# Expert tiles with down two steps behind their transposes, four banks for up, a 24-tile loop body; context in one fp32 matmul, first norm on ScalarE

## The chip, the cores and the metric

The kernel runs on one core of a Trainium2 chip. The metric is the device time of one launch in microseconds (us). TensorE multiplies (PE in the profile, PEld for its weight loads), VectorE (DVE), ScalarE (ACT) and GpSimd (POOL) compute, and SyncE (SP) issues transfers. Each of the five runs its own list of instructions in order and waits on semaphores for the others.

## The reference

The input `x` is 16 batches of 128 x 256 and `ctx` has the same shape. Weights and shapes are cut to what matters:

```python
x = x + xattn(layernorm(x), ctx)
x = x + ffn(layernorm(x))

def xattn(i1, ctx):                       # per batch, 128 x 256
    theta = theta_w @ ctx + theta_b       # 64 x 256
    phi   = phi_w @ i1 + phi_b            # 64 x 256
    p = softmax(theta.T @ phi)            # 256 x 256
    t = (p @ (g_w @ i1 + g_b).T).T        # 64 x 256
    h = relu((t - mean(t)) * rsqrt(var(t) + eps) * gamma + beta)
    return out_w @ h + out_b + ctx

def ffn(x):                               # 2048 tokens of 256
    scores = softmax(x @ Wg.T)            # 16 experts
    # the best 2 of 4 groups, in them the best 4 experts
    y = sum over the 4 experts of score * W2 @ (silu(W1 x) * (W3 x))   # inner size 176
    z = Ws2 @ (silu(Ws1 x) * (Ws3 x))     # shared, inner size 352
    return y + z
```

## The kernel before

**Stages.** After the loads, an attention pipeline runs 21 steps `s`; in step `s` tile `b = s - lag` of 16 (one batch, 128 x 256) passes the part of the chain with that lag. Every engine has a function `step` that lists its parts in a fixed order, so an engine runs the parts of about five tiles interleaved. Then come 22 shared units (two for each of 11 tiles), the expert tiles, the last 10 shared units, and the sums of the routed rows and the output. GpSimd scatters the normalised rows of a tile into its experts' regions, four indirect DMAs (`scatter`) a tile, 11 steps behind the tile; in the attention pipeline these fall into steps 11 to 20 and go on into the shared units.

**Products in halves.** Most operands of matmuls are split into a high and a low f16 part, and three products are summed: theta takes `ctx16` (high by ScalarE in `context_high`, low by GpSimd in `context_low`), phi and g take `xn16` (high by ScalarE in `normalised_high`, low by GpSimd in `normalised_low`) from `xn`, the first layernorm, which VectorE writes in `normalise`. The softmax scores are an fp32 matmul already.

**The two inverse roots.** In step `s` GpSimd computes 1/sqrt(var + eps) twice: for the latent norm of tile `s-3` (`latent_rstd`: `vpos`, then `trs`, from VectorE's `vneg`, for VectorE's `latent_out`), and for the second layernorm of tile `s-4` (`rstd2`: `v`, then `r`, from VectorE's `mv`, for VectorE's `normalise2`). VectorE also makes the low parts of the weights meanwhile (`weights_low`, L949, one in a step).

**Expert tiles.** 80 tiles of 128 gathered rows. For one tile, TensorE multiplies its transposed rows with W1 and W3 (`up`, 6 matmuls of 352 columns into a bank of `U`); ScalarE computes silu (`gate`), VectorE the product (`hidden`), ScalarE its high f16 part (`hidden_high`), VectorE the low (`hidden_low`); TensorE transposes the parts (`transpose_hidden`, 3 matmuls), VectorE copies them to SBUF (`hT`, L1264), TensorE multiplies with W2 (`down`, 5 matmuls), ScalarE scales the result by the token's score (L577), GpSimd scatters it to DRAM (`place_tile`, L1382). SyncE loads the next rows with a transposing DMA, ScalarE issues a small DMA for the scores and places (`load_pair`).

In step `s` TensorE does transposes of tile `s-3`, up of tile `s-1`, down of tile `s-3`. VectorE does the copy `hT` of `s-3`, `hidden_low` of `s-2`, `hidden` of `s-1`. `expert_pipeline` writes 8 steps out, then a hardware loop whose body holds 8 steps (9 turns, L344 on TensorE), then 3 steps for the rest. The place of each tile's weights is read from a table into registers, four at a time (L354), for steps 0 and 4 of the body; at the body's start the registers of the four tiles before are read again.

Of the kernel before, what the change touches and what calls it, by code (L numbers as in the profile page):

```python
# [22 lines left out]
ALU = mybir.AluOpType  # L23
# [46 lines left out]
def build(nc, x, ctx_in, params, halves, w_in, out):  # L70
# [4 lines left out]
    with ExitStack() as stack:  # L75
# [50 lines left out]
        ctx16 = sb("ctx16", [P, 2, 2, T], F16)  # L126
# [3 lines left out]
        r1 = sb("r1", [P, B])  # L130
        xn = sb("xn", [P, 2, T])
# [14 lines left out]
        vneg = sb("vneg", [P, 2])  # L146
        vpos = sb("vpos", [P, 2])
        trs = sb("trs", [P, 2])
# [4 lines left out]
        mv2 = sb("mv2", [P, 2, 2])  # L153
        v2 = sb("v2", [P, 2])
        r2 = sb("r2", [P, 2])
# [75 lines left out]
        def pair(m):  # L231
# [15 lines left out]
                 "chi_ready clo_ready hrlo_ready xc_ready th_mm ph_mm thph_ready g_mm g_ready s_mm max_ready "  # L247
                 "p_ready pt_mm pt_ready rs_ready t_mm tx_ready ts_done ta_done tmv_ready st_mm gmv_done vneg_ready "
                 "v_done trs_ready hc_done hpre_ready ht_mm hr_ready o_mm xr_ready st2_done mv2_ready v2_done "
                 "r2_ready xn2_ready hi_ready lo_ready xt_mm xt_ready l_mm lg_ready wh_ready wl_ready "  # L250
# [17 lines left out]
        LAG = {"hlo_ready": 3, "hT_ready": 3}  # L268
        RS = {n: [sem(f"ex_{n}{m}") for m in range(RING)] for n in LAG}

        def ring_count(name, t, rel=None):

            if isinstance(t, int):
                return 16 * (t // RING + 1) + (16 if t % RING >= RING - LAG[name] else 0)
            m = rel % RING
            return 4 * (t - m) + 16 + (16 if m >= RING - LAG[name] else 0)
# [59 lines left out]
        BODY = MR  # L336
        assert (NT - 2 * RING) % BODY == 0 and BODY % MR == 0 and NT % MR == 0 and 2 * RING == MR

        def expert_pipeline(eng, step, lags=3):


            for s in range(2 * RING):
                step(s, s, None)
            with eng.Fori(2 * RING, NT - BODY + 1, BODY) as i:  # L344
                for v in range(BODY):
# [27 lines left out]
        U, H, Y = [TP, GP], [SP_, PT], [TS, HO]  # L373
# [76 lines left out]
        def _(act):  # L450
# [8 lines left out]
            def theta_phi(b, u):  # L459
# [4 lines left out]
                A(th[:, j, :], TP[0:L, 0:T], ACT.Identity, bias=c("thb", L), scale=1 / WS)  # L464
# [29 lines left out]
            def normalised_high(b, u):  # L494
                act.wait_ge(S["xn_ready"], b + 1)
                wait(act, S["g_mm"], b - 1)
                wait(act, S["ph_mm"], b - 1)
                A(xn16[:, u % 2, 0, :], xn[:, u % 2, :], ACT.Copy).then_inc(S["xhi_ready"], 1)

            def context_high(b, u):  # L500
                if isinstance(b, int) and b in (0, 4):
                    act.wait_ge(ctx_in_s[b // 4], 16)
                wait(act, S["th_mm"], b - 1)
                A(ctx16[:, u % 2, 0, :], ctx_all[:, span(b * T, T)], ACT.Copy).then_inc(S["chi_ready"], 1)
# [9 lines left out]
            def step(s, v):  # L514

                tile(s, v, 2, exps)
                tile(s, v, 0, context_high)
# [5 lines left out]
                tile(s, v, 0, normalised_high)  # L523
# [3 lines left out]
            def gate(G, n, j):  # L527
                act.wait_ge(G["up_mm"], n + 1)
                A(silu[:, j, :], U[j][:, 0:NF], ACT.Silu, scale=1 / WS).then_inc(G["silu_ready"], 1)  # L529
# [6 lines left out]
            def sstep(b, u, first, last):  # L536
                n = 2 * b + u
                if shared(n, 0, first, last):
                    gate(SH, n, u)
# [16 lines left out]
            def load_pair(step_v):  # L556
# [3 lines left out]
                act.dma_start(meta[:, 2 * m:2 * m + 2], at[:, 0:2]).then_inc(meta_in[m % RING], 16)  # L560

            def estep(s, step_v, r):
                v = step_v % RING
                k = (v + 1) % 2
                if has(s, 1):
                    gate(EX, s - 1, k)
# [4 lines left out]
                if has(s, 3):  # L571
                    t = s - 3
                    m = (step_v - 3) % YR
                    wait(act, y_out[m], 4 * (t - m))
                    act.wait_ge(meta_in[m], 4 * (t - m) + 16)
                    act.wait_ge(EX["dn_mm"], t + 1)
                    A(y_sb[:, m, :], Y[k][:, 0:T], ACT.Copy, scale=pair((step_v - 3) % MR)[0]).then_inc(EX["y_ready"], 1)  # L577
                if has(s, 0):
                    load_pair(step_v)
# [4 lines left out]
            expert_pipeline(act, estep)  # L584
# [4 lines left out]
        def _(pe):  # L589
# [189 lines left out]
            def estep(s, step_v, r):  # L779
# [5 lines left out]
                k = (v + 1) % 2  # L785
# [5 lines left out]
                if r is not None and step_v == 0 or r is None and s == NT:  # L791
                    weights.load(s - 4, step_v - 4)
                if has(s, 0) and step_v % 4 == 0:
                    weights.load(s, step_v)
                if has(s, 3):
                    ready("hlo_ready", 3)
                    transpose_hidden(EX["ht_mm"], k)
                if has(s, 1):
                    m = (step_v - 1) % MR
                    pe.wait_ge(xt_in[m], 2 * (s - 1 - m) + 16)  # L800
                    wait(pe, EX["h_ready"], s - 2)
                    up(EX["up_mm"], k, lambda q: xT[:, m, q, :], weights.of[step_v - 1])
                if has(s, 3):
                    ready("hT_ready", 3)
                    if r is None and s >= NT:
                        pe.wait_ge(EX["y_ready"], s - 4)
                    down(EX["dn_mm"], k, Y[k], weights.of[step_v - 3], start=True, stop=True)

            expert_pipeline(pe, estep)
# [5 lines left out]
        def _(dve):  # L815
# [17 lines left out]
            for name, lag in LAG.items():  # L833
                for m in range(RING - lag, RING):
                    dve.sem_inc(RS[name][m], 16)
# [7 lines left out]

            def normalise(b, u):
                j = u % 2
                if isinstance(b, int) and b in R1_WAITS:
                    dve.wait_ge(S["r1_done"], R1_WAITS[b])
                wait(dve, S["xlo_ready"], b - 1)
                V.tensor_scalar(xn[:, j, :], x_all[:, span(b * T, T)], mv1[:, span(b, 1), 0:1].rearrange("p a c -> p (a c)"),
                                r1[:, span(b, 1)], ALU.subtract, ALU.mult).then_inc(S["xn_ready"], 1)  # L850
# [49 lines left out]
            def latent_var(b, u):  # L900
                j = u % 2
                dve.wait_ge(S["gmv_done"], b + 1)
                wait(dve, S["trs_ready"], b - 1)
                V.scalar_tensor_tensor(vneg[:, j:j + 1], gmv[:, j, 0:1], gmv[:, j, 0:1], gmv[:, j, 1:2],
                                       ALU.mult, ALU.subtract).then_inc(S["vneg_ready"], 1)
# [5 lines left out]
            def latent_out(b, u):  # L911
                j = u % 2
                dve.wait_ge(S["hc_done"], b + 1)
                dve.wait_ge(S["trs_ready"], b + 1)
                wait(dve, S["ht_mm"], b - 1)
                V.scalar_tensor_tensor(hpre[:, j, :], tx[:, j, :], trs[:, j:j + 1], c("beta"), ALU.mult, ALU.add).then_inc(S["hpre_ready"], 1)
# [540 lines left out]
```

## Time and profile before

| | us |
|---|---|
| median of 3 runs (lowest, highest) | 428.65 (428.34, 429.24) |
| profiled execution | 428.87 |
| its span in the trace | 426.7 |
| from the first expert up (248.44) in the loop to the last (380.67) | 132.2 |
| attention steps 4 to 20, first `low` to the first shared unit | 38.9 to 182 |

Times in the rows below are from the start of the span; 2.17 us of the profiled execution lie outside it.

### The profile page before, as it was taken

How to read it: one execution, taken by the hardware profiler on the slowest of the kernel's cores; microseconds unless marked ns; L12 is line 12 of the kernel's file. 1: busy time of each engine (PE TensorE's matmuls, PEld its weight loads, DVE VectorE, ACT ScalarE, POOL GpSimd, SP SyncE). 2: the span in 40 equal slices, each digit the busy share in tenths (PEclk: the TensorE clock that was granted, in tenths of full speed). 3: DMA queues.
4: the chain of work that ended last, by engine and by line, in shares of the span. 5: the costliest groups of instructions: out<-in, count | busy, mean ns of one | idle time of the engine just before them, and what ended most of it. 6: DMA issues, size and time to landing. Idle time of an engine off the chain costs nothing.

```text
span 426.7 us, 9907 instructions
## 1 busy us (share of the span) xinstructions
PE 329.8 (77%) x2379; PEld 231.2 (54%) x2380; DVE 276.5 (65%) x976; ACT 209.5 (49%) x553; POOL 235.4 (55%) x284
## 2 busy tenths in 40 slices
PE   0699988996698874168897798998898889897720
PEld 0476755664466653035565566676676667664410
DVE  4558878886797689447554455655565556553696
ACT  1446666555545442344554455655565565554410
POOL 2556675568888888874552154645554554552000
PEclk9998598556555555569999999999999999999985
DMA  8812131223333333423722888865555565414994
GB/s 285 291 49 71 58 116 62 61 88 114 114 114 114 114 115 119 152 98 126 250 83 81 97 136 164 147 133 131 145 134 122 127 152 140 109 23 135 348 352 149
DMA packets 82055, 57.79 MB, mean 135 GB/s; under 512 B 58858, under 2 KB 75501, under 8 KB 82032
## 3 DMA queue, kind: packets, MB, share of 16 engines
q1 hardware_dynamic: 63600, 39.60, 34.3%
q0 software_dynamic: 6912, 17.84, 12.1%
q10 hardware_dynamic: 11520, 0.09, 2.4%
q8 instruction: 9, 0.15, 0.2%
q14 instruction: 14, 0.11, 0.1%
HBM read 24.58 MB, written 24.53 MB: 115 GB/s over the span
## 4 chain that ended last, share of the span: by engine, by line
PE 44%; POOL 22%; DVE 11%; issue 10%; DMA 7%; SPq 2%; ACT 2%; DVEq 0%; POOLq 0%; ACTq 0%
PE bank L716 20%; PE bank L731 12%; POOL slot_rows L1355 8%; DVE x_all L1279 4%; POOL v L1332 3%; POOL r L1334 3%; DMA x_all<-x_dram 3%; PE bank L722 2%; PE bank L624 2%; POOL x_all L1314 2%; DMA w<-ranked 2%; POOL rows_all L1342 2%; PE bank L643 2%; PE bank L598 2%; POOL trs L1326 2%
## 5 line engine op out<-in xcount | busy, mean ns | idle before, releaser
L1382 POOL DMA_INDIRECT ranked<-ctx_all x80 | 78.8, 985 | 79.9 <-ACT ctx_all L577 45.9
L716 PE MATMUL bank<-w,ctx_all 128*128 x480 | 84.7, 313 | 3.2 <-DMA ctx_all<-slot_rows 3.0
L731 PE MATMUL bank<-w,hT 128*128 (+3 forms) x560 | 80.1, 275 | 1.2 <-DVE hT L1264 1.2
L1355 POOL DMA_INDIRECT slot_rows<-rows_all,slot_k x64 | 64.6, 1009 | 28.4 <-PE bank L716 15.6
L1146 DVE SCALAR_TENSOR_TENSOR hid<-bank,silu 128x176 f32<-128x176 f32 x112 | 38.2, 341 | 53.8 <-ACT silu L529 52.4
L529 ACT ACTIVATE silu<-bank 128x176 f32<-128x176 f32 x112 | 35.4, 316 | 54.3 <-PE bank L716 52.2
L731 PEld LDWEIGHTS bank<-w,hT 128*128 128x128 f16 (+1 forms) x560 | 52.4, 98 | 16.2 <-issue 2.9
L534 ACT ACTIVATE hh<-hid 128x176 f16<-128x176 f32 x112 | 39.0, 348 | 38.3 <-DVE hid L1146 36.3
L716 PEld LDWEIGHTS bank<-w,ctx_all 128*128 128x128 f16 x480 | 42.5, 97 | 22.6 <-issue 5.6
L1264 DVE COPY hT<-bank 128x384 f16<-128x384 f16 x80 | 28.6, 358 | 24.3 <-PE bank L724 19.7
L722 PE MATMUL bank<-hal,hh 128*128 128x128 f16 x112 | 25.0, 223 | 23.8 <-DVE hh L1151 11.7
L577 ACT ACTIVATE ctx_all<-bank,ctx_all 128x256 f32<-128x256 f32 x80 | 36.5, 457 | 1.7 <-PE bank L731 1.7
L716 PE MATMUL bank<-w,xT_all 128*128 128x352 f16 x192 | 36.0, 328 | 0.6 <-ACT ctx_all L577 0.6
L722 PEld LDWEIGHTS bank<-hal,hh 128*128 128x128 f16 x112 | 11.0, 98 | 39.6 <-issue 21.9
L1150 DVE TENSOR_TENSOR hh<-hid,hh 128x48 f16<-128x48 f32 x112 | 23.1, 206 | 13.6 <-ACT hh L534 12.8
L1151 DVE TENSOR_TENSOR hh<-hid,hh 128x128 f16<-128x128 f32 x112 | 31.9, 285 | 0.0
L624 PE MATMUL bank<-ph,th 64*128 64x256 f32 x64 | 27.6, 572 | 0.5 <-ACT ph L465 0.5
L473 ACT ACTIVATE p_sb<-bank,nmax 128x256 f32<-128x256 f32 x32 | 14.9, 469 | 25.9 <-DVE nmax L866 25.9
L949 DVE SCALAR_TENSOR_TENSOR w<-wst,w 128x1216 f16<-128x1216 f32 (+1 forms) x18 | 26.0, 1446 | 1.5 <-ACT w L457 1.5
L643 PEld LDWEIGHTS bank<-g_sb,pT 128*128 128x128 f32 x128 | 24.4, 284 | 2.3 <-ACT pT L481 2.1
L643 PE MATMUL bank<-g_sb,pT 128*128 128x64 f32 x128 | 25.3, 366 | 0.4 <-ACT pT L481 0.4
L716 PEld LDWEIGHTS bank<-w,xT_all 128*128 (+1 forms) x192 | 19.2, 102 | 9.9 <-ACT ctx_all L577 0.9
(139 smaller groups left out, 614.4 us busy)
## 6 DMA issues: line engine op xcount, KB each, us to landing
wst<-w_dram SPq DMA_DIRECT2D x18, 608.0 KB, 3.9
w<-ranked SPq DMA_DIRECT2D x16, 512.0 KB, 8.8
slot_rows<-pad_rows SPq DMA_DIRECT2D x17, 144.0 KB
x_all<-x_dram SPq DMA_DIRECT2D x4, 512.0 KB, 7.9
out_dram<-x_all SPq DMA_DIRECT2D x4, 512.0 KB, 4.4
ctx_all<-ctx_dram SPq DMA_DIRECT2D x1, 1536.0 KB, 10.8
ctx_all<-slot_rows SPq DMA_TRANSPOSE x80, 3.4
ctx_all<-slot_rows ACTq DMA_DIRECT2D x80, 1.0 KB
```

What stands on the lines that cost most here:

```text
L529: A(silu[:, j, :], U[j][:, 0:NF], ACT.Silu, scale=1 / WS).then_inc(G["silu_ready"], 1)
L534: A(hh[:, j, 0:NF], hid[:, j, :], ACT.Copy).then_inc(G["hhi_ready"], 1)
L577: A(y_sb[:, m, :], Y[k][:, 0:T], ACT.Copy, scale=pair((step_v - 3) % MR)[0]).then_inc(EX["y_ready"], 1)
L624: i = mm(SP_[:, h * T:(h + 1) * T], th[:, j, h * P:(h + 1) * P], ph[:, j, :], start=True, stop=True)
L643: i = mm(TS[:, h * L:(h + 1) * L], pT[:, j, k * T + h * P:k * T + h * P + P], g_sb[:, j, k * L:(k + 1) * L], start=k == 0, stop=k == 1)
L716: i = mm(U[j][:, 0:UP1], xt(2 * part + k), w[:, span(wcol + wpart * WH + k * UP1, UP1)], start=k == 0 and (wpart, part) == (0, 0), stop=k ...
L722: tr(H16[j][:, 0:P], hh[:, j, 0:FA], ident16)
L731: i = mm(y[:, 0:T], hT[0:rows, j, k * P:(k + 1) * P], w[0:rows, span(col, T)], start=start and n == 0, stop=stop and n == len(parts) - 1)
L1146: V.scalar_tensor_tensor(hid[:, j, :], U[j][:, NF:UP1], 1 / WS, silu[:, j, :], ALU.mult, ALU.mult).then_inc(G["h_ready"], 1)
L1151: V.tensor_tensor(hh[:, j, NF + FB:2 * NF], hid[:, j, 0:FA], hh[:, j, 0:FA], ALU.subtract).then_inc(done, by)
L1355: G.indirect_dma_start(scatter_rows, bass.IndirectOffsetOnAxis(ap=slot_k[:, b * TOPK + k:b * TOPK + k + 1], axis=0), rows32[:, b * ROW32:( ...
L1382: G.indirect_dma_start(ranked, bass.IndirectOffsetOnAxis(ap=pair(m)[1], axis=0), y_sb[:, m % YR, :], None, bounds_check=(TOPK + 1) * TOKEN ...
```

## The change

In the expert tiles, TensorE's step becomes down of `s-5`, transposes of `s-3`, up of `s`. Up has four banks in turn, down two in turn as before. The wait on `hT` looks five steps back. ScalarE does gate of `s-1`, the scaled result of `s-5`, `hidden_high` of `s-1`; VectorE `hidden_low` of `s-2`, then the copy of `s-3`, then `hidden` of `s-1`. TensorE's loop body holds 24 steps (3 turns); the other engines' keep 8. The epilogue has 5 steps.

In attention, theta is one fp32 matmul on the context as loaded. ScalarE normalises: two Identity activations with a scale and a bias, one to f16 and one to fp32; the bias is -mean/std, which takes GpSimd two more operations on 4 tiles at once in `rstd1`. GpSimd's two inverse roots of a step become one pair of operations on two columns, for the latent norm of tile `s-3` and the second layernorm of tile `s-4`, so it waits for both `lvar_ready` and `mv2_ready`.

```diff
-        LAG = {"hlo_ready": 3, "hT_ready": 3}
+        LAG = {"hlo_ready": 3, "hT_ready": 5}
...
-        meta_in = [sem(f"meta_in{m}") for m in range(RING)]
+        meta_in = [sem(f"meta_in{m}") for m in range(MR)]
...
-        BODY = MR
+        LONG = 3 * MR
-        def expert_pipeline(eng, step, lags=3):
+        def expert_pipeline(eng, step, lags=3, body=MR):
...
-        U, H, Y = [TP, GP], [SP_, PT], [TS, HO]
+        U, H, Y = [TP, GP, XB, LB], [SP_, PT], [TS, HO]
...
-            def normalised_high(b, u):
-                act.wait_ge(S["xn_ready"], b + 1)
+            def normalise(b, u):
+                xs = x_all[:, span(b * T, T)]
+                by, off = r1[:, span(b, 1)], nb1[:, span(b, 1)]
...
+                A(xn16[:, u % 2, 0, :], xs, ACT.Identity, scale=by, bias=off).then_inc(S["xhi_ready"], 1)
...
+                A(xn[:, u % 2, :], xs, ACT.Identity, scale=by, bias=off).then_inc(S["xn_ready"], 1)
...
                 if has(s, 0):
+                    if not isinstance(s, int):
+                        act.wait_ge(y_out[v], 4 * (s - MR - v) + 16)
                     load_pair(step_v)
...
             def theta(b, u):
-                pe.wait_ge(S["clo_ready"], b + 1)
...
-                wparts(TP[0:L, 0:T], "thw", ctx16[:, u % 2, :, :]).then_inc(S["th_mm"], 1)
+                mm(TP[0:L, 0:T], c("thw"), ctx_all[:, span(b * T, T)], start=True, stop=True).then_inc(S["th_mm"], 1)
...
+                if has(s, 5):
+                    ready("hT_ready", 5)
+                    wait(pe, EX["y_ready"], s - 6)
+                    down(EX["dn_mm"], (v - 5) % 2, Y[(v - 5) % 2], weights.of[step_v - 5], start=True, stop=True)
                 if has(s, 3):
                     ready("hlo_ready", 3)
-                    transpose_hidden(EX["ht_mm"], k)
-                if has(s, 1):
...
+                    transpose_hidden(EX["ht_mm"], 1 - v % 2)
+                if has(s, 0):
+                    m = step_v % MR
+                    pe.wait_ge(xt_in[m], 2 * (s - m) + 16)
+                    wait(pe, EX["h_ready"], s - 3)
+                    up(EX["up_mm"], v, lambda q: xT[:, m, q, :], weights.of[step_v])
...
-            expert_pipeline(pe, estep)
+            expert_pipeline(pe, estep, 5, LONG)
...
+            def rstd(s):
+                j = s % 2
+                a, z = (0 if s >= 4 else 1), (2 if s < B + 3 else 1)
+                if s < B + 3:
+                    pool.wait_ge(S["lvar_ready"], s - 2)
+                if s >= 4:
+                    pool.wait_ge(S["mv2_ready"], s - 3)
...
+                G.tensor_scalar(veps[:, j, a:z], mvar[:, j, 1 + a:1 + z], EPS, None, ALU.add).then_inc(S["v_done"], 1)
+                pool.wait_ge(S["v_done"], s - 2)
+                G.tensor_tensor(rs[:, j, a:z], veps[:, j, a:z], c("half")[:, a:z], ALU.pow).then_inc(S["rs_done"], 1)
...
-                tile(s, v, 1, context_low)
```

TensorE's list at the start of its expert loop, before. L344 is the loop, L354 the read of four registers, L722 to L724 the transposes, L716 up, ISA rows waits and register work:

```order
L344 UNCONDITIONAL_BRANCH
L344 ISA
L354 TENSOR_LOAD tab_i
L354 ISA
L354 TENSOR_LOAD tab_i
L789 ISA
L722 MATMUL bank<-hal,hh 128x128
L723 MATMUL bank<-hal,hh 128x128
L724 MATMUL bank<-hal,hh 128x128
L800 ISA
L88 REGISTER_ALU
L716 ISA
```

And now, where L345 is the loop, L355 the read and L737 down:

```order
L345 UNCONDITIONAL_BRANCH
L345 ISA
L355 TENSOR_LOAD tab_i
L355 ISA
L355 TENSOR_LOAD tab_i
L355 ISA
L355 TENSOR_LOAD tab_i
L794 ISA
L88 REGISTER_ALU
L737 ISA
L737 MATMUL bank<-w,hT 128x256 x2
L737 ISA
```

The loop start has one register read more, and the step begins with down in the place of the transposes.

GpSimd's list in one step of the attention pipeline with scatters, before (L1342 the low part of the second norm, L1318 `context_low`, L1338 `normalised_low`, L1355 scatters, L1314 the addition of the context):

```order
L1342 TENSOR_TENSOR rows_all<-xn,rows_all 128x256
L1318 TENSOR_TENSOR ctx<-ctx_all,ctx 128x256
L1338 TENSOR_TENSOR xn<-xn 128x256
L1355 DMA slot_rows<-rows_all,slot_k 34945x288 x2
L1324 TENSOR_SCALAR vpos<-vneg 128x1
L1326 TENSOR_TENSOR trs<-vpos,par 128x1
L1314 TENSOR_TENSOR x_all<-x_all,ctx_all 128x256
L1332 TENSOR_SCALAR v<-mv 128x1
L1334 TENSOR_TENSOR r<-v,par 128x1
L1355 DMA slot_rows<-rows_all,slot_k 34945x288 x2
```

And the same step now (L1338 low, L1334 `normalised_low`, L1351 scatters, L1328 and L1330 the merged pair, L1316 the addition):

```order
L1338 TENSOR_TENSOR rows_all<-xn,rows_all 128x256
L1334 TENSOR_TENSOR xn<-xn 128x256
L1351 DMA slot_rows<-rows_all,slot_k 34945x288 x2
L1328 TENSOR_SCALAR veps<-mvar 128x2
L1330 TENSOR_TENSOR rs<-veps,par 128x2
L1316 TENSOR_TENSOR x_all<-x_all,ctx_all 128x256
L1351 DMA slot_rows<-rows_all,slot_k 34945x288 x2
```

`context_low` is gone, and the pair for the second norm stands ahead of the addition, with that of the latent norm.

## Rows read from the trace of the kernel before

**Rows 1.** The page: the clock granted to TensorE in 40 slices of the span, in tenths.

```profile
PEclk9998598556555555569999999999999999999985
```

**Rows 2.** Windows, length, busy PE PEld DVE ACT POOL: attention steps 11-18, expert loop.

```profile
89.30:172.64 83.34, 61.77 (x367) 43.92 (x365) 63.63 (x230) 40.59 (x93) 72.94 (x92) 0.54 0.34 118
248.44:380.67 132.23, 120.99 (x1008) 87.50 (x1009) 76.92 (x288) 73.58 (x215) 70.17 (x72) 1.00 0.62 130
```

**Rows 3.** Timeline of TensorE in a loop body: start, duration, operation, idle before it.

```profile
294.36 1.06 PE L716 MATMUL bank<-w,ctx_all 128*128 x6
295.26 0.71 PE L731 MATMUL bank<-w,hT 128*128 x5
...
295.98 1.06 PE L716 MATMUL bank<-w,ctx_all 128*128 x6
...
304.41 1.06 PE L716 MATMUL bank<-w,ctx_all 128*128 x6
...
307.27 0.23 PE L722 MATMUL bank<-hal,hh 128*128 128x128 f16 x1 [1.25 <-issue]
...
307.63 0.62 PE L716 MATMUL bank<-w,ctx_all 128*128 x3
```

**Rows 4.** Timeline of VectorE in the same body: the copy that down waits for.

```profile
294.72 0.36 DVE L1264 COPY hT<-bank 128x384 f16<-128x384 f16 x1 [0.18 <-PE bank L724]
```

**Rows 5.** The page: the queue that fetches instructions, and ScalarE's scaled result.

```profile
q8 instruction: 9, 0.15, 0.2%
...
L577 ACT ACTIVATE ctx_all<-bank,ctx_all 128x256 f32<-128x256 f32 x80 | 36.5, 457 | 1.7 <-PE bank L731 1.7
```

**Rows 6.** Timeline of GpSimd in attention step 12, one with scatters.

```profile
100.32 0.67 POOL L1342 TENSOR_TENSOR rows_all<-xn,rows_all 128x256 f16<-128x256 f32 x1
100.94 0.67 POOL L1318 TENSOR_TENSOR ctx<-ctx_all,ctx 128x256 f16<-128x256 f32 x1
101.57 0.66 POOL L1338 TENSOR_TENSOR xn<-xn 128x256 f16<-128x256 f32 x1
...
106.34 1.49 POOL L1332 TENSOR_SCALAR v<-mv 128x1 f32<-128x1 f32 x1
...
108.65 1.10 POOL L1355 DMA_INDIRECT slot_rows<-rows_all,slot_k  x1 [0.17 <-issue]
...
111.03 0.68 POOL L1342 TENSOR_TENSOR rows_all<-xn,rows_all 128x256 f16<-128x256 f32 x1
```

**Rows 7.** Timeline of VectorE in that step.

```profile
106.33 1.41 DVE L949 SCALAR_TENSOR_TENSOR w<-wst,w 128x1216 f32 x1
108.51 0.47 DVE L939 TENSOR_SCALAR xn<-x_all,mv,r 128x256 f32 x1 [0.77 <-POOL r L1334]
```

**Rows 8.** Timeline of GpSimd, then of VectorE, in step 19.

```profile
173.48 1.99 POOL L1355 DMA_INDIRECT slot_rows<-rows_all,slot_k  x1 [0.17 <-issue]
```

```profile
173.17 1.44 DVE L949 SCALAR_TENSOR_TENSOR w<-wst,w 128x1216 f16<-128x1216 f32 x1
```

**Rows 9.** Timeline of GpSimd in step 10, before the scatters begin.

```profile
78.94 0.67 POOL L1342 TENSOR_TENSOR rows_all<-xn,rows_all 128x256 f16<-128x256 f32 x1 [2.15 <-ACT rows_all L492]
...
85.55 0.34 POOL L1332 TENSOR_SCALAR v<-mv 128x1 f32<-128x1 f32 x1 [0.66 <-DVE mv L933]
```

**Rows 10.** Groups of TensorE by form, 20 to 183 us: busy, mean ns, idle before.

```profile
L624 PE MATMUL bank<-ph,th 64*128 64x256 f32 x60 | 25.5, 566 | 0.0
L598 PE MATMUL bank<-ctx,small 128*64 128x256 f16 x42 | 11.2, 399 | 1.7 <-POOL ctx L1318 1.7
```

**Rows 11.** Timeline of TensorE at the start of the shared units.

```profile
182.24 0.61 PE L670 MATMUL bank<-hal,rows_all 128*128 128x128 f16 x4 [7.19 <-POOL rows_all L1342]
```

**Rows 12.** Timeline of VectorE in step 5.

```profile
41.30 0.21 DVE L904 SCALAR_TENSOR_TENSOR vneg<-gmv 128x1 f32<-128x1 f32 x1
...
42.02 0.17 DVE L933 BATCH_NORM_AGGREGATE mv<-st 128x2 f32<-128x6 f32 x1
42.11 0.38 DVE L849 TENSOR_SCALAR xn<-x_all,mv,r 128x256 f32<-128x256 f32 x1
```

More of the change, by code:

```diff
@@ L145, in build @@
         gmv = sb("gmv", [P, 2, 2])
-        vneg = sb("vneg", [P, 2])
-        vpos = sb("vpos", [P, 2])
-        trs = sb("trs", [P, 2])
+        mvar = sb("mvar", [P, 2, 3])
+        veps = sb("veps", [P, 2, 2])
+        rs = sb("rs", [P, 2, 2])
         hpre = sb("hpre", [P, 2, 2 * L])
@@ L332, in group @@
                 part(s - lag)
-        BODY = MR
-        assert (NT - 2 * RING) % BODY == 0 and BODY % MR == 0 and NT % MR == 0 and 2 * RING == MR
-        def expert_pipeline(eng, step, lags=3):
+        LONG = 3 * MR
+        assert (NT - 2 * RING) % LONG == 0 and NT % MR == 0 and 2 * RING == MR
+        def expert_pipeline(eng, step, lags=3, body=MR):
             for s in range(2 * RING):
                 step(s, s, None)
-            with eng.Fori(2 * RING, NT - BODY + 1, BODY) as i:
-                for v in range(BODY):
+            with eng.Fori(2 * RING, NT - body + 1, body) as i:
+                for v in range(body):
                     if v % RING == 0:
@@ L516, in step @@
                 tile(s, v, 2, exps)
-                tile(s, v, 0, context_high)
                 tile(s, v, 5, copy_xT)
@@ L522, in step, with gate @@
                 tile(s, v, 4, high)
-                tile(s, v, 0, normalised_high)
+                tile(s, v, 0, normalise)
                 tile(s, v, 2, weights_high, count=NU)
                 group(s, v, 8, route_exp)
-            def gate(G, n, j):
+            def gate(G, n, j, m):
                 act.wait_ge(G["up_mm"], n + 1)
-                A(silu[:, j, :], U[j][:, 0:NF], ACT.Silu, scale=1 / WS).then_inc(G["silu_ready"], 1)
+                A(silu[:, j, :], U[m][:, 0:NF], ACT.Silu, scale=1 / WS).then_inc(G["silu_ready"], 1)
             def hidden_high(G, n, j):
@@ L538, in sstep @@
                 if shared(n, 0, first, last):
-                    gate(SH, n, u)
+                    gate(SH, n, u, u)
                 if shared(n, 1, first, last):
@@ L565, in estep @@
                 if has(s, 1):
-                    gate(EX, s - 1, k)
+                    gate(EX, s - 1, k, (v - 1) % RING)
+                if has(s, 5):
+                    t = s - 5
+                    m = (step_v - 5) % YR
+                    if isinstance(s, int):
+                        wait(act, y_out[m], 4 * (t - m))
+                    p = (step_v - 5) % MR
+                    act.wait_ge(meta_in[p], 2 * (t - p) + 16)
+                    act.wait_ge(EX["dn_mm"], t + 1)
+                    A(y_sb[:, m, :], Y[m % 2][:, 0:T], ACT.Copy, scale=pair(p)[0]).then_inc(EX["y_ready"], 1)
                 if has(s, 0) and step_v % 4 == 0:
@@ L791, in estep @@
                 if r is not None and step_v == 0 or r is None and s == NT:
+                    weights.load(s - 8, step_v - 8)
                     weights.load(s - 4, step_v - 4)
@@ L794, in estep @@
                     weights.load(s, step_v)
+                if has(s, 5):
+                    ready("hT_ready", 5)
+                    wait(pe, EX["y_ready"], s - 6)
+                    down(EX["dn_mm"], (v - 5) % 2, Y[(v - 5) % 2], weights.of[step_v - 5], start=True, stop=True)
                 if has(s, 3):
                     ready("hlo_ready", 3)
-                    transpose_hidden(EX["ht_mm"], k)
-                if has(s, 1):
[L799 to L807, printed above, removed]
-            expert_pipeline(pe, estep)
+                    transpose_hidden(EX["ht_mm"], 1 - v % 2)
[5 more added lines that the diff above has]
+            expert_pipeline(pe, estep, 5, LONG)
             pe.wait_ge(EX["y_ready"], NT)
@@ L832, in _ @@
             dve.wait_ge(par_in, 32)
-            for name, lag in LAG.items():
-                for m in range(RING - lag, RING):
-                    dve.sem_inc(RS[name][m], 16)
+            for name in LAG:
+                for m in range(RING):
+                    if ring_start(name, m):
+                        dve.sem_inc(RS[name][m], ring_start(name, m))
             dve.wait_ge(S["meta_set"], 1)
@@ L1121, in step @@
                 group(s, v, 9, group_before)
-                tile(s, v, 0, normalise)
                 group(s, v, 10, slots_by_rank)
@@ L1244, in sstep @@
                 if shared(n, 0, first, last):
-                    hidden(SH, n, u)
+                    hidden(SH, n, u, u)
                 if isinstance(b, int) and first == 0:
@@ L1260, in estep @@
                 k = (v + 1) % 2
+                if has(s, 2):
+                    hidden_low(EX, s - 2, v % 2, RS["hlo_ready"][(v - 2) % RING], 16)
                 if has(s, 3):
@@ L1264, in estep @@
                     V.tensor_copy(hT[:, k, :], H16[k]).then_inc(RS["hT_ready"][(v - 3) % RING], 16)
-                if has(s, 2):
-                    hidden_low(EX, s - 2, v % 2, RS["hlo_ready"][(v - 2) % RING], 16)
                 if has(s, 1):
-                    hidden(EX, s - 1, k)
+                    hidden(EX, s - 1, k, (v - 1) % RING)
             expert_pipeline(dve, estep)
```

112 lines of the change are left out of this document (43 added, 69 removed).

## Prediction

> **What bounds the kernel now.** I read the granted clock first, then the two stages that the change touches as windows, then a timeline of one repeating unit of each.
>
> The granted clock is the upper level (2.4 GHz) through the whole expert stage and mostly the lower one (1.2 GHz) in the attention pipeline [rows 1]. So the same matmul costs about twice as much there, and durations of one stage are not carried to the other.
>
> In the expert loop TensorE is busy 120.99 of 132.23 us, while VectorE, ScalarE and GpSimd are busy 77, 74 and 70 [rows 2]: about 1.0 to 1.1 us per tile, against TensorE's pace. That pace, seen between two ups within a body, is 295.98 - 294.36 = 1.62 us, and there the matmuls stand back to back [rows 3]. Over a body's end the same distance is 307.63 - 304.41 = 3.22 us, with 1.25 us of idle time put down to issue: at that place stand the branch and two reads of registers. From the first to the last up of the loop there are 72 tiles; 72 x 1.615 = 116.3, so 132.23 - 116.3 = 16.0 us is overhead. Eight body ends between them at 1.6 make 12.8; the rest, 3.2, is spread over the nine second register reads in mid-body, 0.35 each.
>
> Why does a body's end show in full? Down of a tile waits for the copy of its own transposes, made in the same step. The copy ends at 294.72 + 0.36 = 295.08, and down starts at 295.26 [rows 3, 4]. So TensorE's instruction stream is held in each step until just before its matmuls run out. It enters the body's end with no lead, and all the work there lies bare.
>
> In attention steps 11 to 18 the bound is GpSimd: busy 72.94 of 83.34 us, where TensorE and VectorE are at 62 and 64 [rows 2]. In step 12 its rows follow each other without a wait on another engine, from 100.32 to 111.03, or 10.71 us [rows 6]. The shared units begin when its last `low` is done: TensorE idles 7.19 us for it [rows 11]. So what these steps lose moves the rest of the kernel forward by as much.
>
> **Expert tiles.** Now down uses a copy two steps old. The hold on the copy goes, and the stream of instructions can run ahead of the matmuls until the next limit: the low hidden part three steps back, and up's bank, which is free as soon as the product four tiles back is made. The low part of a tile has one step more between up and its transposes, 1.62 us, of which ScalarE's scaled result, 0.46 us [rows 5], which now stands ahead of the high part, takes some; what is left, about 1.2 us, is my estimate of the lead. (The copy itself gets more, nearly two steps.) Two body ends are left inside the loop in the place of eight. Each reads one register group more (the price of a read is bounded by mid-body, 0.35, and by the end, 1.6), so each end has about 2.0 us of work; the lead hides 1.2 of it and 0.8 shows, 1.6 for both. The mid-body reads, 0.35 each, are hidden. The entry reads one group more and gets 0.6 us for what is left there. Sum: 16.0 - 1.6 - 0.6 = 13.8 us gained. Bounds: 16.0 if everything is hidden. If no lead forms, six ends become mid-body reads, 6 x (1.6 - 0.35) = 7.5, less three added reads at about 0.5, or 6.
>
> The other engines keep bodies of 8 tiles and their own ends. The busiest has 1.07 us per tile of 1.615 [rows 2], so some 0.5 us per tile, 4 us per body, for its end; I cost that at nothing. The new wait of ScalarE before the small DMA (the scatter of eight tiles back) has behind it only the next gate; it looks back three and a half steps, 5.6 us, and the old ring of four results already allows no more than four steps.
>
> **Attention, steps 11 to 19.** From GpSimd's step go `context_low`, 101.57 - 100.94 = 0.63, and the second pair of inverse-root operations, 108.65 - 106.34 = 2.31 [rows 6], in all 2.94 us. Not all is saved. That pair's first operation took 1.49 us there, and 0.34 us in step 10 [rows 9]; the 1.49 coincides with VectorE's weights operation, 106.33 to 107.74 [rows 7]. In step 19 a scatter took 1.99 us beside the same operation, against 1.10 in step 12 [rows 6, 8]. So the hold belongs to VectorE's operation and falls on whatever GpSimd runs then. Now it is the third scatter. I charge 1.1 us for it (0.9 by the two scatter rows, 1.3 by the waiting that ends with the weights operation), and 0.1 for the wider merged pair: 2.94 - 1.2 = 1.7 us a step, or 9.0 instead of 10.7.
>
> Eight steps at 1.7 are 13.6 us. In two of them VectorE has the routing of a group of four tiles, which made step 10 last 89.30 - 78.94 = 10.4 us without a scatter [rows 2, 9]. There the floor is VectorE's; I take off 1.2 for each, and 0.7 more over the rest since VectorE (63.63 of 83.34) closes in on 9 us steps, and add 0.5 for step 19: 13.6 - 2.4 - 0.7 + 0.5 = 11.0. Bounds: 17 with no hold at all, 3 if another engine stops it early.
>
> **Attention, the rest.** Steps 4 to 10 have no scatters and GpSimd waits in them. The inverse root of the latent norm could start when `vneg` was done, 41.51; now it also waits for `mv`, 42.19 [rows 12], or 0.7 us later on the way to `latent_out`. Against it VectorE loses `normalise`, 0.38 [rows 12], and the 0.77 wait of `normalise2` for the second pair [rows 7]. I take the sum as zero, with ends of 2 us gained and 3 lost. Theta: an fp32 product is two instructions of 566 ns, 1.13 us; three f16 ones of 399 ns are 1.20 [rows 10]. By these means nothing changes; I allow 0.5 us per tile. It is hidden, since TensorE is idle for a quarter of the steps that count. ScalarE's second Identity takes the place of `context_high`, and it is busy half the time [rows 2]. At the start GpSimd has two small operations more before the first phi: nothing to 1.7 us.
>
> **Sum.** The profiled execution took 428.87 us, 0.22 above the median. 428.87 - 13.8 - 11.0 = 404.1; I say 404, with a range of its own of 399 to 410.
>
> **The rivals.**
> *No lead forms* (TensorE's stream runs no further ahead than now, or up or the transposes wait where down did). Then the loop gives 6 and the sum is 428.87 - 6 - 11 = 412. For it: nothing in the trace shows how far the stream can run ahead. Against it: the copy is the only wait that coincides with down in every step. Chance 0.15.
> *Attention gives nothing* or up to 3 us: with 2.9 us off GpSimd another chain takes over at once, that of VectorE, or the merged pair's two waits. 428.87 - 13.8 - 1.5 = 413.6. For it: both other engines are at three quarters of the steps. Chance 0.19.
> *The long body has to be fetched again.* Instructions came in nine fetches in 0.2% of the queues' time, some 1.5 us each (0.002 x 426.7 x 16 / 9), so none was repeated for the nine turns [rows 5]. A body of 24 tiles is three times as long. If two fetches stand bare at each of two ends and one at the entry, it is 5 x 1.5 = 7.5 us less: 411; with one at each end 407. Chance 0.07.
> The Trainium skill, Runtime: NRT & Kernel Launch, section Instruction fetch mechanics, says that a taken branch to a target outside the two pages at hand forces a fetch before execution goes on. No run here shows it yet, the nine fetches agree with a short body that stays.
> *Slower.* `latent_out` of tile `s-3` now waits for the second norm's variance of `s-4`, which follows that tile's out projection, residual and statistics; and these follow the `latent_out` of the step before. So a loop closes over one step through four engines. It costs at least the 0.7 us of rows 12 where nothing covers it. It decides when each of 17 steps is longer than before by 13.8 / 17 = 0.8 us, so that the expert gain is gone; at 1.1 us it gives 428.87 - 13.8 + 18.7 = 433.8. Against it: in step 12 GpSimd reaches the pair long after both inputs are there. Chance 0.05.
> *Both gains small* (6 and 2): 421. Chance 0.04.
>
> **How the numbers follow.** The forecast has 0.5. The range is 396 (both upper bounds nearly) to 419 (both rivals with one gain lost, and 5 us of early steps); it leaves out the slower case, the case of small gains and tails. A measurement tells about 0.2% (0.9 us) from no change. Faster 0.93, the same 0.02, slower 0.05.
>
> **What would show it.** Expert: no issue wait of 1.2 us in the mean, ups 1.61 to 1.62 apart also over the 24-tile body, and only two places with 2 to 3 us; more than nine packets on the instruction queue would speak for refetching. Attention: `low` rows 9 us apart in steps 11 to 17, the third scatter near 2 us beside the weights operation, the merged pair without a wait on `mv`. If GpSimd shows waits on `mv` or `lvar` in steps 11 to 18, the attention term is wrong.

## The result and the profile after

The changed kernel takes 412.37 us in the median of 10 runs (410.44 to 414.48), against 428.41 of the kernel before in the same sessions: a ratio of 0.9624 with a 95% interval of 0.9592 to 0.9655, or 16 us less. The forecast was 404 with its own range of 399 to 410 and a wide range of 396 to 419; the direction and the wide range held, the likeliest case and its own range did not. The time is that of the rival in which attention gives almost nothing (413.6). Here and below a time is the median of all runs of a kernel, and a ratio compares its fast runs with fast runs of the kernel before in the same session.

Five marks of the two traces, in us from the start of the span, say in which stage the 14.6 us of the two profiled spans lie:

| | before | after | moved by | share of the stage |
|---|---|---|---|---|
| first `low` of GpSimd | 38.87 | 37.55 | -1.3 | -1.3 |
| last `low` | 180.34 | 177.63 | -2.7 | -1.4 |
| first expert up | 234.30 | 231.20 | -3.1 | -0.4 |
| last expert up | 380.67 | 364.04 | -16.6 | -13.5 |
| first sum of the routed rows | 398.16 | 383.59 | -14.6 | +2.1 |

From the first to the last expert up the change gave 13.5 us, up to the last `low` 2.7, and the end took 2.1 back. The first mark lies between 35.4 and 39.5 in the nine traces of kernels with the new theta and norm, so its 1.3 us are not put down to the change.

**Expert loop.** The windows of the changed kernel, attention from step 11 to 18 and the expert loop from its ninth up on; columns as in [rows 2]:

```profile
93.03:169.72 76.69, 60.25 (x357) 41.79 (x355) 59.43 (x223) 42.45 (x94) 59.89 (x69) 0.57 0.39 125
245.31:364.04 118.73, 115.49 (x997) 88.05 (x995) 73.15 (x284) 73.60 (x213) 71.01 (x71) 1.00 0.77 147
```

TensorE is now busy 97% of the loop (115.49 of 118.73), against 91% in [rows 2]. Its timeline at the two ends of the long body:

```profile
282.63 1.06 PE L722 MATMUL bank<-w,ctx_all 128*128 x6
283.52 0.71 PE L737 MATMUL bank<-w,hT 128*128 x5
...
284.24 1.06 PE L722 MATMUL bank<-w,ctx_all 128*128 x6
286.96 0.72 PE L737 MATMUL bank<-w,hT 128*128 x5 [1.66 <-issue]
...
287.70 1.07 PE L722 MATMUL bank<-w,ctx_all 128*128 x6
...
324.81 1.06 PE L722 MATMUL bank<-w,ctx_all 128*128 x6
326.20 0.72 PE L737 MATMUL bank<-w,hT 128*128 x5 [0.32 <-issue]
...
326.93 0.92 PE L722 MATMUL bank<-w,ctx_all 128*128 x5
```

From up to up over an end it is 287.70 - 284.24 = 3.46 us at the first and 326.93 - 324.81 = 2.12 at the second, where the eight ends took 3.0 to 3.2 each, one of them in [rows 3]. After the first end no distance within the body is over 1.64, so the register reads in mid-body, 1.97 before, have gone under the matmuls. The waits of TensorE in the loop were 11.5 us of issue in 17 places before; now this view has:

```profile
PE bank L737 <- issue: 2.0, 2, 1.7
PE bank L722 <- DMA ctx_all<-slot_rows: 1.1, 1, 1.1
```

**Attention.** Step 12, in which VectorE has no slots of a group of tiles to assign, is the step that the prediction drew. GpSimd in it, then one row of VectorE:

```profile
103.09 0.68 POOL L1338 TENSOR_TENSOR rows_all<-xn,rows_all 128x256 f16<-128x256 f32 x1
...
106.82 0.26 POOL L1328 TENSOR_SCALAR veps<-mvar 128x2 f32<-128x2 f32 x1
107.16 0.72 POOL L1330 TENSOR_TENSOR rs<-veps,par 128x2 f32<-128x2 f32 x1
...
108.76 2.24 POOL L1351 DMA_INDIRECT slot_rows<-rows_all,slot_k  x1 [0.18 <-issue]
111.31 0.96 POOL L1351 DMA_INDIRECT slot_rows<-rows_all,slot_k  x1 [0.30 <-issue]
112.30 0.68 POOL L1338 TENSOR_TENSOR rows_all<-xn,rows_all 128x256 f16<-128x256 f32 x1
```

```profile
108.66 1.41 DVE L948 SCALAR_TENSOR_TENSOR w<-wst,w 128x1216 f32 x1
```

It lasts 112.30 - 103.09 = 9.2 us, where 9.0 was forecast and 10.7 was before [rows 6], and the third scatter, beside VectorE's weights operation, has taken over the hold (2.24 us). But in step 14 VectorE assigns the slots of a group. GpSimd, then VectorE:

```profile
124.24 0.96 POOL L1351 DMA_INDIRECT slot_rows<-rows_all,slot_k  x1 [0.30 <-issue]
128.15 0.24 POOL L1328 TENSOR_SCALAR veps<-mvar 128x2 f32<-128x2 f32 x1 [2.94 <-issue]
128.47 0.72 POOL L1330 TENSOR_TENSOR rs<-veps,par 128x2 f32<-128x2 f32 x1
```

```profile
125.07 0.21 DVE L903 SCALAR_TENSOR_TENSOR mvar<-gmv 128x1 f32<-128x1 f32 x1
125.19 0.42 DVE L926 BATCH_NORM_STATS2 st<-x_all 128x6 f32 x1
...
127.14 0.23 DVE L1074 TENSOR_TENSOR slot<-bank,base 128x64 f32<-128x64 f32 x1 [1.20 <-PE bank L700]
...
127.82 0.18 DVE L932 BATCH_NORM_AGGREGATE mvar<-st 128x2 f32<-128x6 f32 x1
127.91 0.39 DVE L1082 TENSOR_TENSOR onek<-onek,slot 128x256 f32<-128x256 f32 x1
129.28 0.77 DVE L915 SCALAR_TENSOR_TENSOR hpre<-tx,rs,par 128x128 f32<-128x128 f32 x1 [0.97 <-issue]
```

GpSimd stands idle for 2.94 us ahead of the merged pair, which starts at 128.15, just behind VectorE's aggregate for the second norm (127.82 + 0.18 = 128.00). The latent variance was ready at 125.28. Between the two lie the statistics and VectorE's routing operations, one of which waits 1.20 us for TensorE. Then VectorE itself waits 0.97 us for the pair that it held up. In step 18, the other one with a group's slots, GpSimd is idle for 2.26 us at the same place. For all of steps 11 to 18 this view has

```profile
POOL veps L1328 <- issue: 6.3, 4, 2.9
```

where before there was no wait at an inverse root. This is the sign that the prediction had set for a wrong attention term. By step, from `low` to `low`, taken from the timelines:

| kernel | steps 5 to 8 | step 9 | step 10 | steps 11 to 19 | of them step 14 |
|---|---|---|---|---|---|
| before | 31.4 | 8.65 | 10.35 | 91.0 | 11.05 |
| after | 33.4 | 10.04 | 12.02 | 84.6 | 12.46 |

Steps 11 to 19 gave 6.4 us, not 11.0, and steps 5 to 10 lost 5.0 us, where nothing was forecast.

**The end.** GpSimd's last scatters of expert results:

```profile
367.10 1.10 POOL L1377 DMA_INDIRECT ranked<-ctx_all  x1 [0.69 <-issue]
368.50 0.98 POOL L1377 DMA_INDIRECT ranked<-ctx_all  x1 [0.30 <-issue]
369.79 0.98 POOL L1377 DMA_INDIRECT ranked<-ctx_all  x1 [0.30 <-ACT ctx_all L576]
371.08 0.98 POOL L1377 DMA_INDIRECT ranked<-ctx_all  x1 [0.30 <-issue]
372.37 0.98 POOL L1377 DMA_INDIRECT ranked<-ctx_all  x1 [0.30 <-issue]
```

From the second on they follow each other every 1.29 us. The last starts 8.3 us after the last up (372.37 - 364.04); before, it started 6.0 us after it (386.66 - 380.67). The first sum waits for the load of these rows:

```profile
383.59 1.23 DVE L1277 SCALAR_TENSOR_TENSOR x_all<-w,x_all 128x1024 f32<-128x1024 f32 x1 [2.06 <-DMA w<-ranked]
```

### The profile page after: what moved, and what is told of

Its sections match the earlier page's. It is cut to its first block, busy times and chain, and to the rows that moved or that the text cites. A ratio compares the mean times of both kernels' runs of the same rounds, so it can differ in the third digit from the quotient of the medians.

```text
span 412.1 us, 9843 instructions
## 1 busy us (share of the span) xinstructions
PE 329.9 (80%) x2363; PEld 232.5 (56%) x2364; DVE 265.6 (64%) x960; ACT 217.2 (53%) x553; POOL 208.9 (51%) x246
## 4 chain that ended last, share of the span: by engine, by line
PE 23%; DVE 10%; issue 8%; DMA 7%; SPq 7%; POOL 6%; ACT 2%; POOLq 1%; ACTq 0%; DVEq 0%
PE bank L722 12%; PE bank L737 8%; SPq L423 6%; DVE x_all L1277 4%; DMA ranked<-ctx_all 3%; POOL slot_rows L1351 2%; POOL ranked L1377 2%; DMA w<-ranked 2%; DMA ctx_all<-slot_rows 2%; PE bank L728 1%; PE bank L729 1%; PE bank L730 1%; POOL rows_all L1338 1%; DVE hid L1144 1%; DMA slot_rows<-rows_all,slot_k 1%
## 5 line engine op out<-in xcount | busy, mean ns | idle before, releaser
L1377 POOL DMA_INDIRECT ranked<-ctx_all x80 | 80.8, 1009 | 66.8 <-ACT ctx_all L576 36.6
L722 PE MATMUL bank<-w,ctx_all 128*128 x480 | 85.8, 316 | 3.8 <-DMA ctx_all<-slot_rows 3.7
L1351 POOL DMA_INDIRECT slot_rows<-rows_all,slot_k x64 | 70.6, 1104 | 27.9 <-PE bank L722 15.7
L737 PE MATMUL bank<-w,hT 128*128 (+3 forms) x560 | 80.0, 275 | 2.7 <-issue 2.6
L737 PEld LDWEIGHTS bank<-w,hT 128*128 128x128 f16 (+1 forms) x560 | 52.4, 98 | 18.1 <-issue 4.4
L722 PEld LDWEIGHTS bank<-w,ctx_all 128*128 128x128 f16 x480 | 43.7, 99 | 22.5 <-issue 4.8
L576 ACT ACTIVATE ctx_all<-bank,ctx_all 128x256 f32<-128x256 f32 x80 | 37.6, 470 | 3.3 <-PE bank L737 2.8
L722 PE MATMUL bank<-w,xT_all 128*128 128x352 f16 x192 | 36.2, 330 | 0.8 <-ACT ctx_all L576 0.8
L728 PE MATMUL bank<-hal,hh 128*128 128x128 f16 x112 | 25.0, 223 | 12.3 <-DVE hh L1149 11.9
L722 PEld LDWEIGHTS bank<-w,xT_all 128*128 (+1 forms) x192 | 19.2, 102 | 10.1 <-ACT ctx_all L576 1.0
L730 PE MATMUL bank<-hal,hh 128*128 128x128 f16 x112 | 24.6, 220 | 0.0
L729 PE MATMUL bank<-hal,hh 128*128 128x128 f16 x112 | 24.6, 220 | 0.0
```

Of the source, the lines that this page charges most:

```text
L576: A(y_sb[:, m, :], Y[m % 2][:, 0:T], ACT.Copy, scale=pair(p)[0]).then_inc(EX["y_ready"], 1)
L722: i = mm(U[j][:, 0:UP1], xt(2 * part + k), w[:, span(wcol + wpart * WH + k * UP1, UP1)], start=k == 0 and (wpart, part) == (0, 0), stop=k ...
L728: tr(H16[j][:, 0:P], hh[:, j, 0:FA], ident16)
L729: tr(H16[j][:, P:2 * P], hh[:, j, FA - FZ:NF + FB], ident16)
L737: i = mm(y[:, 0:T], hT[0:rows, j, k * P:(k + 1) * P], w[0:rows, span(col, T)], start=start and n == 0, stop=stop and n == len(parts) - 1)
L1351: G.indirect_dma_start(scatter_rows, bass.IndirectOffsetOnAxis(ap=slot_k[:, b * TOPK + k:b * TOPK + k + 1], axis=0), rows32[:, b * ROW32:( ...
```

## The experiments

The theory after the result: the expert term is right in its mechanism, the lead; the attention term failed because the merged pair waits for the second norm's aggregate, which VectorE makes late. The rivals: theta in fp32 ate the gain; the attention part gave its gain and the expert part lost it; the long body alone, not the lead, gave the expert gain.

**One part of the change at a time.** The first kernel is the one before with the diff's expert part (`LAG`, `U`, `meta_in`, `estep` and `expert_pipeline`); the four semaphores that it then lacks are saved by sharing counters:

```diff
-        LAG = {"hlo_ready": 3, "hT_ready": 3}
+        LAG = {"hlo_ready": 3, "hT_ready": 5}
...
-            expert_pipeline(pe, estep)
+            expert_pipeline(pe, estep, 5, LONG)
```

> The kernel before with the expert part of the change alone. By the two traces the expert tiles gave 13.5 us up to the last up and the end gave back about 1.5: 428.4 - 12 = 416.4 us (415 to 418). The rival, that the attention part gives its 11 us after all and the expert stage is what falls short, would put this kernel at 422 or more.

Measured 415.8 us, ratio 0.968 (0.9625 to 0.9736). Its attention runs as before (steps 5 to 10: 50.5, steps 11 to 19: 91.1), from first to last expert up it takes 130.5 us against 146.4 before, and from there to the first sum 19.5 against 17.5. So both the gain of the loop and the loss at the end belong to the expert part.

The other half, the diff's attention part alone:

```diff
-                wparts(TP[0:L, 0:T], "thw", ctx16[:, u % 2, :, :]).then_inc(S["th_mm"], 1)
+                mm(TP[0:L, 0:T], c("thw"), ctx_all[:, span(b * T, T)], start=True, stop=True).then_inc(S["th_mm"], 1)
...
-                tile(s, v, 4, rstd2)
```

> The kernel before with the attention part of the change alone. By the two traces it moves the start of the shared units forward by 2.7 us: 428.7 - 2.7 = 426 us (424 to 427.5). If the attention part does give its 11 us and the expert part loses them, it takes 418.

Measured 424.7 us, ratio 0.9917 (0.988 to 0.9953): 3.6 us less than before. Steps 5 to 10 take 55.0, steps 11 to 19 take 84.5, as in the whole change. The two ratios multiply to 0.960, against 0.9624 for both: they add within the intervals, and the attention gain was lost in attention.

**The merged pair.** GpSimd's two inverse roots as two pairs again, in the old places:

```diff
-                if 3 <= s < B + 4:
-                    rstd(s)
+                tile(s, v, 3, latent_rstd)
                 tile(s, v, 2, add_context)
+                tile(s, v, 4, rstd2)
```

> The changed kernel with GpSimd's two inverse roots as two pairs of operations again, in their old places. If the merged pair's wait cost the early steps and the group steps their time, steps 5 to 10 (from low to low) take about 51 us in all as before the change, not 55.4, while the steps with scatters get 1.2 us longer: 413 to 417 us. If theta or the norm on ScalarE costs it, steps 5 to 10 stay at 55 and the scatter steps only get longer: 420 us or more.

And, in another kernel, the merged pair kept, but VectorE's aggregate put right behind its statistics:

```diff
                 tile(s, v, 4, stats2)
+                tile(s, v, 4, aggr2)
                 group(s, v, 10, rank_one_hot)
                 group(s, v, 10, slots)
                 group(s, v, 9, group_equal)
                 tile(s, v, 3, latent_centre)
-                tile(s, v, 4, aggr2)
```

> The changed kernel with VectorE's second-norm aggregate moved right behind its statistics, ahead of the routing operations of a group and of the latent centring. If the attention gain was lost because the merged inverse roots wait for this aggregate, it is available up to 2.3 us sooner in the three steps with a group of lag 10, some 0.4 us in the others: 408 us (406 to 411), with shorter steps 10, 14 and 18. If theta in fp32 or the norm on ScalarE is what costs, nothing changes: 412.4, within 1.

| kernel | time | ratio to before | steps 5 to 8 | step 9 | step 10 | steps 11 to 19 | of them step 14 |
|---|---|---|---|---|---|---|---|
| two pairs | 409.05 | 0.9497 (0.9468 to 0.9527) | 29.0 | 9.62 | 10.41 | 87.4 | 10.95 |
| aggregate first | 408.82 | 0.9535 (0.9505 to 0.9566) | 32.1 | 9.99 | 10.40 | 82.4 | 10.48 |

GpSimd's timeline in step 14 with the aggregate first:

```profile
121.44 0.97 POOL L1351 DMA_INDIRECT slot_rows<-rows_all,slot_k  x1 [0.30 <-issue]
123.28 0.39 POOL L1328 TENSOR_SCALAR veps<-mvar 128x2 f32<-128x2 f32 x1 [0.88 <-DVE mvar L903]
123.76 0.72 POOL L1330 TENSOR_TENSOR rs<-veps,par 128x2 f32<-128x2 f32 x1
```

The wait ahead of the pair fell from 2.94 to 0.88 us, now for the latent variance, and the step from 12.46 to 10.48. Step 10 fell by 1.6 with either remedy. Both beat the change, for different reasons: two pairs repair the early steps and cost 2.8 us in steps 11 to 19; the aggregate repairs the group steps and keeps GpSimd's saving. The first came out below its expected range (413 to 417): steps 5 to 10 took 49.1 us instead of 51, and I had priced the second pair at 1.2 us in each of nine steps. It cost 0.6 to 1.3 us in steps 11 to 13 and 15 to 17, but steps 14 and 18 became 1.5 and 0.4 us shorter, without the long wait.

**Theta.** The fp32 product is made twice; the second overwrites the first.

```diff
+                mm(TP[0:L, 0:T], c("thw"), ctx_all[:, span(b * T, T)], start=True, stop=True)
                 mm(TP[0:L, 0:T], c("thw"), ctx_all[:, span(b * T, T)], start=True, stop=True).then_inc(S["th_mm"], 1)
```

> The changed kernel with the fp32 theta product made twice (the second overwrites the first). It adds 1.1 us of TensorE's time to each of 16 attention steps at the lower clock. If theta's price were what ate the attention gain (0.3 us more than the three f16 products cost 8 us), this costs some 15 to 30 us: 427 or more. If the merged inverse roots did, TensorE has room in most steps, and it costs 0 to 8 us: 412 to 420.

Measured 411.45 us, ratio 0.9561 (0.9503 to 0.962): not slower than the change (0.9624). 1.1 us more of TensorE in each step moves nothing that can be told apart in the total, although steps 10 and 14 are 0.8 us longer and steps 11 to 19 take 85.9 us instead of 84.6. The mean granted clock of its runs is 0.84 to 0.86, that of the change's 0.81 to 0.85, so a part of the price may be hidden by the clock. The 15 us or more that were expected if theta ate the gain are not there.

**Lead or fewer ends.** Two kernels take these apart. The changed kernel with the short body:

```diff
-        LONG = 3 * MR
+        LONG = MR
```

> The changed kernel with TensorE's loop body at 8 tiles again, eight ends inside the loop instead of two. If an early instruction stream hides part of each end, as the two ends of the changed kernel show (1.85 and 0.5 us over the pace), six more cost about 1.2 each and the kernel takes 419 to 420 us (415 to 424), and the reads in mid-body stay hidden (ups 1.61 apart). If the stream has no lead and only the fewer ends gave the gain, it loses 6 x 1.6 and takes 422 or more, with 1.97 in mid-body.

And the kernel before with the long body alone:

```diff
-            expert_pipeline(pe, estep)
+            expert_pipeline(pe, estep, 3, 3 * MR)
```

> The kernel before with TensorE's loop body of 24 tiles and nothing else. If the lead of the instruction stream gives most of the expert gain, this has none, and only six ends of 1.6 us become mid-body reads of 0.35: 7.5 us less, 421.5 us (420 to 423), with mid-body still at 1.97. If the length of the body gave the gain, it comes to 416 or 417.

The short body with the lead takes 414.74 us, ratio 0.9652 (0.962 to 0.9684), 2.4 us more than the change in the medians, with intervals that overlap; I had expected 6 or 7 more, and it lies just below the range (415 to 424). The long body without the lead takes 421.89, ratio 0.985 (0.9805 to 0.9896), as forecast. TensorE's timeline over an end of the short body with the lead, and below it that of a mid-body of the long one without it:

```profile
284.73 1.06 PE L722 MATMUL bank<-w,ctx_all 128*128 x6
286.04 0.72 PE L737 MATMUL bank<-w,hT 128*128 x5 [0.25 <-issue]
...
286.77 1.06 PE L722 MATMUL bank<-w,ctx_all 128*128 x6
```

```profile
294.01 1.06 PE L716 MATMUL bank<-w,ctx_all 128*128 x6
294.90 0.71 PE L731 MATMUL bank<-w,hT 128*128 x5
295.78 0.23 PE L722 MATMUL bank<-hal,hh 128*128 128x128 f16 x1 [0.17 <-issue]
...
295.99 0.32 PE L716 MATMUL bank<-w,ctx_all 128*128 x1
```

With the lead this end costs 286.77 - 284.73 - 1.62 = 0.4 us instead of 1.6, and seven of the eight do; without it mid-body is still 295.99 - 294.01 = 1.98. From the ninth up to the last it takes 130.6 us before, 124.1 with the long body alone, 118.6 with the lead alone and 118.7 with both (116.4 in the kernel with the expert part only, where both ends are short). So the lead is worth 12 us of loop by itself; the long body is worth 6.5 by itself, and 0 to 3 once the lead is there (115.7 to 118.7 in the six traces with both).

**One step instead of two.** In the changed kernel down takes tile `s-4`, and ScalarE scales `s-4`:

```diff
-        LAG = {"hlo_ready": 3, "hT_ready": 5}
+        LAG = {"hlo_ready": 3, "hT_ready": 4}
```

> The changed kernel with down one step behind its transposes instead of two. The copy then ends about 0.7 us before its use, and the last results are scaled one step sooner. If the lead needs two steps, the ends and mid-body reads show again, 1 us at each end and up to 0.35 at each read, 5 us or more in all: 415 to 419. If one step gives all the lead that the low hidden part allows, the loop stays as it is and the end gains up to 1.5 us: 411 to 412.5.

Measured 412.38 us, ratio 0.9624 (0.9569 to 0.9679), the time of the change, in four runs that spread from 407.8 to 414.4. The total agrees with the second expectation, the loop lies between the two: after the first end, ups are 1.67 to 1.74 apart at the reads in mid-body, and 2.64 and 2.53 over the two ends, so each read shows with 0.1 us and each end with 1.0, although an end here reads two groups of registers and not three; the loop from the ninth up on takes 118.5 us, 2.1 more than with the expert part alone. The last scatter starts 7.55 us after the last up instead of 8.33. One step gives most of the lead.

**A better kernel.** Both remedies in the changed kernel: two pairs up to step 10, where GpSimd waits anyway, the merged pair from step 11 (`FROM`) to 18, and the aggregate first as above.

```diff
-                if 3 <= s < B + 4:
+                if FROM <= s < B + 3:
                     rstd(s)
+                else:
+                    tile(s, v, 3, latent_rstd)
```

> The changed kernel with two pairs of inverse roots up to step 10, the merged pair from step 11 on, and the aggregate right behind its statistics. If the wait of the merged pair is what lengthens the early steps, and GpSimd's load what lengthens the later ones, steps 5 to 10 take 49 us as with two pairs, steps 11 to 19 take 82.5 as with the aggregate first, and the kernel 405 us (403.5 to 407). If the two do not add, it stays at 408 to 409.

Measured 404.07 us, ratio 0.942 (0.9377 to 0.9463), against 0.9624 of the change. Steps 5 to 10 take 48.0 (28.2, 9.54 and 10.22), steps 11 to 19 take 82.4. The two add, and attention gives 11.1 us from step 5 to 19 (2.46 and 8.67): by chance the sum that was forecast, in another division. The same with down one step behind:

> The kernel with the mixed inverse roots and down one step behind its transposes. The end of the expert tiles gains 0.8 us by the trace of the one-step kernel, its loop loses about that: 404 us, within 1.5, if both add as before. If the one-step lead costs more once the stage starts earlier, 406 or more.

Measured 404.41 us, ratio 0.9454 (0.9407 to 0.95): no difference that can be told from the one above.

## Why the prediction missed its size

**Expert tiles: the mechanism held, the size came partly by luck.** The stream had been held by the copy, and with the copy two steps old the mid-body reads vanished and the ends shrank. That was tested against fewer ends. The forecast of 13.8 us counts from the eighth up, the first in the loop before, to the last. Over that stretch the change gave 11.1 us (121.15 against 132.23), and the kernel with the expert part alone 13.8 (118.4); the 13.5 from first to last up hold 2.4 us from the steps ahead of it, which the forecast did not count. The two ends cost 1.84 and 0.50 us, 0.8 each in the forecast; in the five other traces with this body and lead the first costs 0.6 to 1.1 and the second 0.4 to 0.5. One up in the first turn of the changed kernel waits 1.1 us for its rows, and at the first end TensorE's stream waited for arriving rows until 283.99, 0.25 us ahead of the last up of the body; at the second it passed that wait 1.37 us ahead. That this made the first end longer is read from one trace, not tested.

**The end: missed.** The sum has no term for the longer epilogue: I had costed it at nothing. TensorE gets through it faster, but GpSimd drains the last results at 1.29 us each, and 2.1 us came back. A stage whose results leave through a second engine ends no sooner than that engine.

**Attention, steps 11 to 19: the step that failed.** The term was "eight steps at 1.7" less what VectorE's group steps hold back, 11.0 us; it gave 6.4. Ordinary steps gave 1.5 us (9.2 us long) and the hold moved to the third scatter as argued. The group steps were given a saving of 0.5 us each over a floor of VectorE's work, to 10.2 us; they took 12.46 (step 14) and 9.65 (step 18), longer than before (11.05 and 9.07), because the merged pair waits for the aggregate behind the routing. With the aggregate first step 14 takes 10.48, near the floor, and the stretch gains 8.7 us. Most of the remaining 2.3 us are smaller savings at both ends of the stretch (there steps 11 and 18 gain 0.9 and 0.2, and step 19, for which 0.5 was added, loses 0.2).

**Attention, the rest: missed by 5 us.** The 0.7 us by which the merged pair starts later was read from step 5, an early step without a group, and set off against savings; the sum was taken as zero. Step 10 took 12.02 us instead of 10.35, and either remedy brings it back to 10.4. Step 9 took 10.04 instead of 8.65, but still 9.99 with the aggregate first and 9.62 with two pairs: about 0.4 us of it belong to the pair, and where the other 1.0 comes from stays open. Steps 5 to 8 take 31.4 before, 28.2 to 29.0 in three traces with two pairs, and 30.0 to 33.4 in six with the pair merged from the start. So the savings are there, 2.4 us and more, and the merge costs some 1 to 5. How much is open, since kernels whose attention is the same differ by 3 us (33.4 in the change, 30.0 with the one-step lag), and so does the clock granted there:

```profile
PEclk9997585565566565557999899999999999999985
```

```profile
PEclk9998698568666585558999899999999999999685
```

The first is the changed kernel, the second the one-step kernel, with more of the upper level in slices 5 to 14. But the short body, at 0.90 of the clock in these four steps, takes 32.8, so the clock is not shown to be the reason.

**The rivals.** That no lead forms is refuted by the short body. That attention gives nothing (0 to 3 us, chance 0.19) is what came: 2.7 us, through "the merged pair's two waits". The mechanism was that of the rival on the slower side: I set its price at 0.7 us or more in each of 17 steps and dismissed it by step 12, where the inputs are early. In step 12 the pair indeed waits for nothing; in steps 14 and 18 it waits 2.94 and 2.26 us. That is a class of steps that I had counted for VectorE's work and not for the new wait. That the long body is fetched again was to show in more than nine packets on the instruction queue, and there are 12, as in the kernel before with the long body. But their times speak against it: four start at 249.3, 261.0, 270.6 and 281.5, in the first turn of the loop, and the next at 375.3, behind its last up, so the second and third turn fetched nothing. Three packets more fit the longer body, fetched once.

```profile
q8 instruction: 12, 0.20, 0.2%
```

The rule that I set beside this rival (the Trainium skill, Runtime: NRT & Kernel Launch, Instruction fetch mechanics) would have a fetch ahead of each jump back to a page that is no longer at hand. With this length of body, on TensorE, the trace shows none: no packet of the queue lies at either end, and at the second one 0.5 us over the pace is the whole cost, less than the 0.9 to 1.5 us that one packet took.

## What to carry to other kernels

When two small operations of different chains are merged, the merged one starts at the later input and holds both chains; price it at the worst class of steps (here those with the routing of a group), not at a typical one. Where an engine's instruction stream is held just before its matmuls run out, moving the wait a step or two back can be worth more than making the loop longer (12 us against 6.5 here). And look at who takes the last results out of a stage before an epilogue is called free.

## What the hardware showed that I had not expected

An fp32 product of 1.1 us on TensorE, added in each of 16 steps with TensorE busy for four fifths of steps 11 to 18 (60.25 of 76.69), cost nothing that could be measured in the total (0.9561 against 0.9624), though its runs had a somewhat higher clock. A scatter by GpSimd that began beside VectorE's operation on the weights took 2.24 us instead of 0.98, so a saving on GpSimd of 2.9 us in step 12 was worth 1.5.
